# A convolution block with a Fourier enhancement: the projection in fp16 halves, two chunks behind, and convolution output loaded for two chunks at once

**Profile.** The page is one execution under the profiler, slowest core; times in us unless marked ns, Lnnn a source line. Parts: engine busy times, 40 slices in busy tenths (PEclk is TensorE's granted clock), DMA queues, the critical chain, the costliest instruction groups (busy, mean ns, idle before and its releaser), DMA issues.

```text
span 4704.1 us, 104236 instructions
## 1 busy us (share of the span) xinstructions
PE 4087.3 (87%) x31008; PEld 2867.8 (61%) x31008; DVE 2856.0 (61%) x5691; ACT 2562.5 (54%) x4265; POOL 1473.6 (31%) x1416
## 2 busy tenths in 40 slices
PE   7789979899788997989979899799997899887972
PEld 4676657666575655756567565675666666576650
DVE  5872479625795257942679327892369823797233
ACT  5674457545575455744657446564456654665420
POOL 1345113350143502434024440335303252133510
PEclk9899999999899998999989999899998999999985
DMA  5369639995499945998469984699747997389949
GB/s 165 116 211 335 227 109 323 335 327 183 130 329 331 322 165 153 336 334 291 165 184 332 328 291 142 209 341 327 260 145 239 330 336 243 118 283 326 331 139 299
DMA packets 869381, 1186.41 MB, mean 252 GB/s; under 512 B 122622, under 2 KB 519343, under 8 KB 869072
## 3 DMA queue, kind: packets, MB, share of 16 engines
q1 hardware_dynamic: 819920, 1144.61, 73.0%
q0 software_dynamic: 49152, 37.87, 3.7%
HBM read 666.27 MB, written 478.15 MB: 243 GB/s over the span
## 4 chain that ended last, share of the span: by engine, by line
PE 52%; DVE 25%; issue 12%; DMA 3%; SPq 3%; ACT 2%; DVEq 1%; POOL 0%; ACTq 0%; POOLq 0%
PE ps L1336 21%; DVE work L890 9%; PE ps L1346 9%; PE ps L1195 5%; DVE work L895 4%; PE ps L1283 3%; DVE xr L914 3%; PE ps L1179 3%; DVE work L741 2%; PE ps L1184 2%; PE ps L1202 2%; DMA out<-xr 1%; SPq L378 1%; PE ps L1191 1%; ACT side L592 1%
## 5 line engine op out<-in xcount | busy, mean ns | idle before, releaser
L1283 PE MATMUL ps<-work,arena 128*128 128x384 f16 x3072 | 1044.2, 340 | 124.9 <-DVE work L895 49.8
L946 DVE SCALAR_TENSOR_TENSOR yst<-ps,xr 128x512 f32<-128x512 f32 x512 | 330.0, 686 | 1089.9 <-PE ps L1336 1086.6
L495 POOL DMA_DIRECT2D ends<-arena x384 | 210.2, 550 | 2049.3 <-DVE arena L750 1216.7
L1336 PE MATMUL ps<-work,pwh 128*128 128x512 f16 x3072 | 755.8, 383 | 99.3 <-issue 99.1
L1283 PE MATMUL ps<-work,side 128*128 128x224 f16 x3072 | 804.6, 262 | 3.1 <-ACT side L592 1.7
L1283 PE MATMUL ps<-work,ends 128*128 128x192 f16 x3072 | 762.7, 248 | 0.0
L890 DVE TENSOR_TENSOR work<-work,k_mask 128x2304 f16<-128x2304 f16 x512 | 692.0, 1351 | 4.1 <-PE ps L1283 0.4
L1283 PEld LDWEIGHTS ps<-work,arena 128*128 (+1 forms) x3072 | 442.4, 144 | 261.7 <-issue 235.0
L530 POOL TENSOR_TENSOR work<-work 128x1536 f16<-128x1536 f32 x128 | 397.0, 3102 | 649.8 <-ACT work L645 649.8
L1336 PEld LDWEIGHTS ps<-work,pwh 128*128 128x128 f16 x3072 | 303.9, 105 | 413.8 <-issue 115.1
L1346 PEld LDWEIGHTS ps<-k_winT,yst 128*128 128x128 f32 x4096 | 496.8, 192 | 35.7
(11 more groups left out here) (198 smaller groups left out, 6659.2 us busy)
## 6 DMA issues: line engine op xcount, KB each, us to landing
xr<-in_x SPq DMA_DIRECT2D x512, 512.0 KB, 7.2
block_out<-yst SPq DMA_DIRECT2D x256, 512.0 KB, 5.7
xr<-block_out SPq DMA_DIRECT2D x256, 512.0 KB, 6.0
out<-xr SPq DMA_DIRECT2D x256, 512.0 KB, 5.1
conv_out<-work SPq DMA_DIRECT2D x512, 192.0 KB, 4.9
conv_out<-yst SPq DMA_DIRECT2D x512, 192.0 KB, 4.7
arena<-conv_out SPq DMA_DIRECT2D x128, 768.0 KB, 8.1
work<-conv_out SPq DMA_DIRECT2D x120, 768.0 KB, 7.7
```

The source lines that it names most:

```text
L946: ins = V.scalar_tensor_tensor(out=yst[g][:, h, :], in0=ps[2 * g + h][:, :], scalar=1.0 / (PW1_SCALE * PW_SCALE), in1=xr[s][:, h, :], op0= ...
L1283: return T.matmul(out, lhs, rhs, start=start, stop=stop, skip_group_check=True)
L1336: mm = T.matmul(ps[2 * g + h][:, :], w[:, q, h * P:(h + 1) * P], parts[d][:, 2 - q if g else q], start=(i == 0 and q == 0), stop=(i == 2 a ...
```

**Timings so far.**

| what | value |
|---|---|
| median of three runs | 4698.91 us (4696.85 to 4700.07) |
| the profiled execution's own time | 4705.87 us |
| span of its profile, granted TensorE clock | 4704.1 us, 0.939 of full |
| TensorE products / weight loads busy | 4087.3 us (87%) / 2867.8 us (61%) |
| VectorE / ScalarE / GpSimd busy | 2856.0 us (61%) / 2562.5 us (54%) / 1473.6 us (31%) |
| moved by DMA | 1186.41 MB, mean 252 GB/s |
| stage D, from issue to landing (medians) | x 7.2 us, convolution output 8.1 and 7.7 us, store of yst 5.7 us |

**Task.**

```python
fused = jnp.concatenate(outs, axis=1)                     # outs: depthwise 3x3, 5x5, 7x7 of 128 channels
sel_pw = pw_w[:, :3 * k]
out = jnp.einsum('bchw,oc->bohw', fused, sel_pw) + pw_b[None, :, None, None]
x = out + residual                                        # block output, layer 0
...
x_proj = jnp.einsum('bchw,mc->bmhw', x, w_in)             # layer 1: 256 channels to 16 maps
f = jnp.fft.fftshift(jnp.fft.fft2(x_proj, norm='ortho'), axes=(-2, -1))
...                                                       # angles with most energy, gain per frequency
x_enh = jnp.fft.ifft2(jnp.fft.ifftshift(f_enh, axes=(-2, -1)), norm='ortho').real
out = x + jnp.einsum('bmhw,cm->bchw', x_enh, w_out)
```

**Change tried.** The projection is made of fp16 products: block output is split into a high half (ScalarE) and a low half (VectorE), in four buffers that lie in the arena; w_in, times 64, is split the same way, and the inverse of 64 is folded into the first Fourier table. For each chunk there are eight products of the high half with 32 columns (high and low of w_in) and eight of the low half with 16 columns, all in one accumulation group; VectorE then sums the two column groups. The projection of chunk c stands inside the pointwise products of chunk c+2, after the first six. The convolution's output is loaded for two chunks by one transfer, in runs of 1536 bytes in place of 768, into two buffers of twice the size; the first buffer is in the arena. The early load before stage D brings two chunks in place of one. The new tile `win` is filled once at the start.

```diff
@@ -115,7 +117,7 @@
 
         G = ROWS * OUT3
         work3 = sb("work3", [P, 8 * G], F16)
-        gl = [w[:, 2 * G * g:2 * G * (g + 1)].bitcast(F32) for w in (work3, arena) for g in range(2)]
+        gl = [w[:, 0:4 * G].bitcast(F32).rearrange("p (x h f) -> p x h f", x=NTX, h=2) for w in (arena, work3)]
         gh = [work3[:, 4 * G + G * g:4 * G + G * (g + 1)] for g in range(2)]
         glo = [work3[:, 6 * G + G * g:6 * G + G * (g + 1)] for g in range(2)]
         f2 = work3[:, 0:4 * MP].bitcast(F32).rearrange("p (r m u) -> p r m u", r=2, m=M)
...
@@ -123,6 +125,8 @@
         t3 = 8 * G - 2 * VCH * TCH
         toep = [w.rearrange("p (h c f) -> p h c f", h=2, c=VCH) for w in (work2[:, 0:2 * VCH * TCH], work3[:, t3:8 * G])]
         EARLY = P - 16
+        y_hl = [[arena[:, 4 * G + (2 * h + g) * KH * CHUNK:4 * G + (2 * h + g + 1) * KH * CHUNK].rearrange("p (h x) -> p h x", h=KH)
+                 for g in range(2)] for h in range(2)]
         assert t3 >= 2 * G and CR == VCH
         FC = 2 * KH * HID
         fc1T = work3[:, 4 * MP:4 * MP + FC].bitcast(F32).rearrange("p (h o) -> p h o", h=KH)
...
@@ -400,7 +408,7 @@
                         for s in range(GST):
                             sp.wait_ge(g_out[s], n * GI + 16 * (EARLY // GST + 1))
                             sp.sem_inc(passed["sp"], 1)
-                        sp.dma_start(gl[0].rearrange("p (x f) -> p x f", x=NTX)[0:EARLY], g_dram[0:EARLY, :, 0, 0, :])\
+                        sp.dma_start(gl[0][0:EARLY], g_dram[0:EARLY, :, 0, :, :])\
                             .then_inc(g_early, 16)
                 if mix:
                     mix_group(n, J4 - 1, 3, False, False)
...
@@ -417,15 +425,16 @@
                 sp.sem_inc(passed["sp"], 1)
 
                 def load_d(j, s):
-                    load_g(j, s)
+                    if s % 2 == 0:
+                        load_g(j, s // 2)
                     load_x(n, 2, j, s)
 
-                def load_g(j, s, free=True):
+                def load_g(j, i, free=True):
                     if free:
-                        sp.wait_ge(glo_done, n * NCH + j * 4 + (s + 1 + C2 - 4))
+                        sp.wait_ge(glo_done, n * NCH + j * 4 + (2 * i + 2 + C2 - 4))
                         sp.sem_inc(passed["sp"], 1)
-                    sp.dma_start(gl[s].rearrange("p (x f) -> p x f", x=NTX),
-                                 g_dram[:, :, bass.ds(j * 2 + s // 2, 1), s % 2, :].rearrange("c x y f -> c x (y f)")).then_inc(g_in[s], 16)
+                    sp.dma_start(gl[i], g_dram[:, :, bass.ds(j * 2 + i, 1), :, :].rearrange("c x y h f -> c x (y h) f"))\
+                        .then_inc(g_in[i], 16)
 
                 def store_y(j, s):
                     sp.wait_ge(x_used, n * XQ + j * 4 + (s + 1 + 2 * NCH + CX))
...
@@ -433,14 +442,12 @@
                     sp.dma_start(y_dram[:, :, bass.ds((j * 4 + s) * CHUNK, CHUNK)].rearrange("h p x -> p h x"),
                                  yst[s % 2]).then_inc(y_out[s % 2], 16)
 
-                sp.dma_start(gl[0].rearrange("p (x f) -> p x f", x=NTX)[EARLY:P], g_dram[EARLY:P, :, 0, 0, :])\
-                    .then_inc(g_in[0], 16)
-                load_x(n, 2, 0, 0)
-                for s in range(1, 3):
-                    load_g(0, s, False)
+                sp.dma_start(gl[0][EARLY:P], g_dram[EARLY:P, :, 0, :, :]).then_inc(g_in[0], 16)
+                for s in range(2):
                     load_x(n, 2, 0, s)
-                load_g(0, 3, False)
-                load_x(n, 2, 0, 3)
+                load_g(0, 1, False)
+                for s in range(2, 4):
+                    load_x(n, 2, 0, s)
                 store_y(0, 0)
                 for s in range(1, 4):
                     load_d(1, s - 1)
...
@@ -527,7 +534,7 @@
                 with pool.Fori(0, J4) as j:
                     for s in range(4):
                         pool.wait_ge(gh_done, n * NCH + j * 4 + (s + 1))
-                        PL.tensor_tensor(glo[s % 2], gl[s], gh[s % 2], ALU.subtract).then_inc(glo_done, 1)
+                        PL.tensor_tensor(tiles(glo[s % 2]), gl[s // 2][:, :, s % 2, :], tiles(gh[s % 2]), ALU.subtract).then_inc(glo_done, 1)
 
             with pool.Fori(0, B) as n:
                 phase_c(n)
...
@@ -635,18 +642,39 @@
 
             def phase_d(n):
 
+                def convert(j, s):
+                    act.wait_ge(g_in[s // 2], n * (16 * J4) + j * 16 + 16)
+                    act.wait_ge(pw_ready, n * NCH + j * 4 + (s + 1))
+                    S.copy(tiles(gh[s % 2]), gl[s // 2][:, :, s % 2, :]).then_inc(gh_done, 1)
+
+                def high_block(j, s):
+                    act.wait_ge(x_used, n * XQ + j * 4 + (s + 1 + CX + 2 * NCH))
+                    act.wait_ge(xp_ready, n * NCH + j * 4 + (s + 1))
+                    S.copy(y_hl[0][s % 2], yst[s % 2]).then_inc(yh_done, 1)
+
+                def add_bias(j, s):
+                    act.wait_ge(x_in[s], n * XI + j * 16 + (2 * XI1 + 16))
+                    act.sem_inc(passed["act"], 1)
+                    for h in range(KH):
+                        S.activation(xr[s][:, h, :], xr[s][:, h, :], ACT.Identity,
+                                     bias=k["pwb"][:, h:h + 1]).then_inc(xb_done, 1)
+
                 act.wait_ge(g_early, n * 16 + 16)
                 act.sem_inc(passed["act"], 1)
-                with act.Fori(0, J4) as j:
+                for s in range(2):
+                    convert(0, s)
+                    add_bias(0, s)
+                for s in range(2, 4):
+                    convert(0, s)
+                    high_block(0, s - 2)
+                    add_bias(0, s)
+                with act.Fori(1, J4) as j:
                     for s in range(4):
-                        g = s % 2
-                        act.wait_ge(g_in[s], n * (16 * NCH // 4) + j * 16 + 16)
-                        act.wait_ge(pw_ready, n * NCH + j * 4 + (s + 1))
-                        S.copy(gh[g], gl[s]).then_inc(gh_done, 1)
-                        act.wait_ge(x_in[s], n * XI + j * 16 + (2 * XI1 + 16))
-                        for h in range(KH):
-                            S.activation(xr[s][:, h, :], xr[s][:, h, :], ACT.Identity,
-                                         bias=k["pwb"][:, h:h + 1]).then_inc(xb_done, 1)
+                        convert(j, s)
+                        high_block(j + (s - 2) // 4, (s - 2) % 4)
+                        add_bias(j, s)
+                for s in range(2, 4):
+                    high_block(J4 - 1, s)
 
             def phase_e1(n):
                 for g in range(0, 4, 2):
...
@@ -710,10 +738,13 @@
...
+            V.tensor_scalar(win[:, :, 0:M], k["winT"][:], WIN_SCALE, None, ALU.mult).then_inc(setup, 1)
+            dve.wait_ge(setup, SETUP - 6)
+            V.scalar_tensor_tensor(out=win[:, :, M:2 * M], in0=k["winT"][:], scalar=WIN_SCALE, in1=win[:, :, 0:M],
+                                   op0=ALU.mult, op1=ALU.subtract).then_inc(setup, 1)
...
...
@@ -941,28 +972,34 @@
                     dve.wait_ge(pw_ready, n * NCH + j * 4 + (s + 1 + C2))
                     dve.wait_ge(xb_done, n * (KH * NCH) + j * 8 + KH * (s + 1))
                     dve.wait_ge(y_out[g], n * YI + j * 32 + 16 * (s // 2 + 1))
-                    dve.wait_ge(xp_ready, n * NCH + j * 4 + (s + 1))
                     for h in range(KH):
                         ins = V.scalar_tensor_tensor(out=yst[g][:, h, :], in0=ps[2 * g + h][:, :], scalar=1.0 / (PW1_SCALE * PW_SCALE),
                                                      in1=xr[s][:, h, :], op0=ALU.mult, op1=ALU.add)
                     ins.then_inc(x_used, 1)
 
+                def low_block(j, s):
+                    dve.wait_ge(yh_done, n * NCH + j * 4 + (s + 1))
+                    V.tensor_tensor(y_hl[1][s % 2], yst[s % 2], y_hl[0][s % 2], ALU.subtract).then_inc(yl_done, 1)
+
                 def project_out(j, s):
                     dve.wait_ge(xp_ready, n * NCH + j * 4 + (s + 1 + C2))
-                    V.tensor_copy(xproj[:, :, bass.ds((j * 4 + s) * ROWS, ROWS)].rearrange("p m y -> p y m"),
-                                  ps[4 + s % 2][:, 0:ROWS * M].rearrange("p (y m) -> p y m", y=ROWS)).then_inc(xp_out, 1)
-
-                for s in range(4, GST):
-                    dve.wait_ge(g_out[s], n * GI + 16 * (P // GST + 1))
-                    dve.sem_inc(passed["dve"], 1)
-                block_sum(0, 0)
-                with dve.Fori(0, J4 - 1) as j:
+                    V.tensor_reduce(xproj[:, :, bass.ds((j * 4 + s) * ROWS, ROWS)].rearrange("p m y -> p y m"),
+                                    ps[4 + s % 2][:, 0:ROWS * 2 * M].rearrange("p (y t m) -> p y m t", y=ROWS, t=2),
+                                    AX.X, ALU.add).then_inc(xp_out, 1)
+
+                for s in range(2):
+                    block_sum(0, s)
+                    low_block(0, s)
+                for s in range(2, 4):
+                    block_sum(0, s)
+                    project_out(0, s - 2)
```

(59 more changed lines are left out.)

**Effect.** New time over old: 1.0071, so slower.

| | before | after |
|---|---|---|
| median | 4697.88 us (4 runs, 4691.78 to 4700.07) | 4727.64 us (4 runs, 4722.95 to 4735.79) |
| ratio to before | | 1.0071, 95% interval 1.0059 to 1.0083 |
| span of the profile, granted clock | 4704.1 us, 0.939 | 4725.1 us, 0.924 |
| TensorE products busy | 4087.3 us | 3838.3 us |
| VectorE / ScalarE busy | 2856.0 / 2562.5 us | 3437.8 / 2807.6 us |

A forecast was written before the change was run, and what follows sets the result against it. The prediction took the DMA transfers as the bound once TensorE's projection got cheaper: 4699 - 64 (stage) + 12 (image ends) - 5 (start with two chunks loaded) = 4642 us, with a range of 4575 to 4708 us.

The forecast's parts named there:

- The projection gets cheaper: Projection on TensorE: 16 fp16 products take about 0.85 us a chunk instead of 1.69, so TensorE needs 4.75 us a chunk.
- After that the transfers are the bound: Block output and projection stage: 1.835 MB a chunk at about 341 GB/s takes 5.37 us, longer than TensorE's 4.75 us.
- Two-chunk loads are harmless, and longer runs may help a little more: Convolution output loads: longer runs bring 5.37 to 5.33 us a chunk, so the stage saves 0.25 us x 256 = 64 us.
- VectorE gains 2 x 0.69 us and does not set the pace: Low-half subtraction: VectorE gains 2 x 0.69 us, reaching about 3.1 us a chunk, and does not set the pace.
- The early load of two chunks returns 5 us: Start of the stage: two chunks already loaded return about 5 us in all.
- The end of each image grows by 12 us in all: After the last block sum, high half, low half and projection add about 1.5 us x 8 = 12 us.
- The way to slower that was named: Block output store, queued behind 1536 KB loads, lands in 10 us: about 4760 us; slower at all had chance 0.15.

**Why the prediction was wrong.**

The kernel took 4727.6 us, 0.7% more than before (ratio 1.0071, 1.0059 to 1.0083), where 4642 us had been forecast. The main cause is that the convolution's output for two chunks comes in one transfer, so that the first chunk counts as landed only with the second. With each such load split into two transfers of one chunk, and the buffers and the early load as in the change, the kernel took 4597.1 us; and single-chunk loads in pairs took 4584.2 us, but 4722.9 us when ScalarE had to wait for both of a pair before converting the first. Of the 85 us between forecast and result, 45 lie in the stage that forms block output and projection, which got 18.5 us shorter and not 64, and 35 in the gap between the convolution's last product and that stage's first, which got 30 us longer and not 5 shorter.

- **The projection gets cheaper (forecast 1.69 to 0.85 us a chunk).** Right in kind, and too cautious: it took 0.60 us in the chain of waits. At the full clock TensorE's own work fell to 3.89 + 0.60 = 4.49 us a chunk. With the projection changed alone the kernel took 4647.6 us, 51 us less than before.
- **After that the transfers are the bound, at 341 GB/s (5.37 us a chunk).** This step failed. The rate had been read from stretches in which TensorE or VectorE set the pace, and a rate that was reached is no ceiling. The same bytes moved at 365 GB/s (5.02 us a chunk) once the loads were split. In the change they moved at only 335 GB/s on average (1.835 MB in 5.48 us), and leaving out 14% of the bytes shortened the stage by 54 us of 1403, not by 14%. With the projection alone changed the stage took 5.30 us a chunk, close to the 5.33 of the forecast, but that is luck: the same bytes took 5.07 us when the single-chunk loads were issued in pairs.
- **Two-chunk loads are harmless, and longer runs may help a little more.** This is the step that turned the sign. The sum gave 0.25 us a chunk for the stage; it was 0.07 (0.03 of the difference is that the sum began at 5.58 us a chunk, where the stage before took 5.55). In one round that the timeline shows, a two-chunk buffer took 23.3 us for four chunks: 10.1 us from issue to the first conversion, 8.7 us of use, and 4.5 us until the load, behind a store that waits for a block sum, was issued again. With split loads the first part is 6.8 us. The merged transfer lands 9.7 us after its issue (median), and only then is its first chunk converted; of two transfers issued together the first lands after 7.1 us and the second after 9.5. Waiting for both of a pair cost 139 us. DMA: Bandwidth & Descriptors in the Trainium skill says (Why a DMA increments its semaphore by 16 and not by 1) that only the full 16 tells that all the data has landed. The trace agrees: ScalarE waits for the 16, and in that round it began 10.1 us after the issue.
- **VectorE gains 2 x 0.69 us and does not set the pace.** This missed a wait: the subtraction took 2.42 us on average over the kernel, between 1.22 and 3.30 us. In 240 of 256 chunks it started while a subtraction of GpSimd ran, and ended 1.08 us (median) after GpSimd's end; the other 16 took 1.22 us, less than the 1.38 of the forecast. It is in the loop, since ScalarE's wait for a load delays the high half, then the low half, the block sum and the store; with half of the subtraction left out the kernel took 4662.1 us. The row that the forecast took for it reads one operand from PSUM, this one reads two from SBUF.
- **The early load of two chunks returns 5 us.** The opposite: it stands ahead of the convolution's last stores, which open the stage, and the gap grew by 30 us over eight images. With one chunk loaded early again the gap fell by 23 us, and 22 of them came back in the stage, so this part can't be had by that alone. With each large load split, the early load unchanged, the gap fell by 14 us; how the two causes share it was not taken apart.
- **The end of each image grows by 12 us in all.** It grew by 8.1.
- **The way to slower that was named**, a store of block output landing in 10 us, did not happen: the median was 5.8 us in the stage of the second image. The late landing was that of the large loads.

What stays open: why loads in pairs beat loads of one chunk at a time by 63 us (4584.2 against 4647.6 us). The second load of a pair is issued one store earlier than alone, which gives a reason, but no run isolated it. What runs of 1536 bytes are worth by themselves was not tried either, as a run of that length holds both chunks.

**What to carry to other kernels.**

A reader that waits for a transfer waits for all of it (9.7 us here, where a first chunk by itself landed after 7.1), so merging the loads of two work items moves the first item's start to the second's arrival. Issue them together and let them land separately: here that was worth 131 us against the merged load (4597.1 against 4727.6 us). A rate reached in a stretch where an engine set the pace is a floor of what the transfers can do; before it is used as a bound, look which engine was full there. And a cheaper engine pays only as far as the loop of load, use and release behind it goes round faster: add that loop up from the timeline, the stores in the issuing queue's order included.

**What the runs showed of the hardware.**

VectorE and GpSimd held each other up. In the change's timeline GpSimd's subtraction runs from 1007.49 to 1010.59 us; VectorE's, of two operands in SBUF, starts at 1008.39 and ends at 1011.66, that is 1.07 us after GpSimd's end. GpSimd's next, at 1011.03, takes 3.60 us instead of 3.10. So it is throughout the change: 240 of VectorE's 256 subtractions start under one of GpSimd's and end 1.08 us after its end (median; all between 1.07 and 1.09), and the 16 others take 1.22 us. With half of the columns left out the ends lie 0.55 us behind, and those that start alone take 0.69 us. SBUF — State Buffer in the Trainium skill (who interferes with whom) says that a VectorE instruction with two inputs in SBUF contends with a GpSimd instruction that reads SBUF, and that whoever comes second waits for the first; the trace agrees.

A single packet's time hardly depends on the length of its run beyond the bytes: in the stage from 941 us on the median packet took 36 ns for 768 bytes (before), and 65 ns for 1536 and 84 ns for 2048 (after). A chunk's 1024 packets of 768 bytes are 36.9 us of DMA engine time by these medians, and 512 of 1536 bytes 33.3 us, spread over 16 engines: 0.22 us a chunk, in favour of the longer runs, and small beside the 0.46 us a chunk between 5.48 and 5.02 us that the merged transfer cost.

From 941 to 1000 us the granted clock was 1.00 of full speed before, 0.94 with the change, and 1.00 with the loads split; its mean over the stage of all images was 0.99, 0.94 and 0.98. In the change it fell after a pause: TensorE had waited 2.81 us for the low half until 1011.81, and from 1012.50 to 1015.70 us the clock was 0.50 of full (1.2 GHz in place of 2.4), then 1.00 again. Six pointwise products in that spell, and six after it:

```profile
1012.21 2.54 PE L1375 MATMUL ps<-work,pwl 128*128 128x512 f16 x6
...
1018.18 1.46 PE L1375 MATMUL ps<-work,pwl 128*128 128x512 f16 x6
```

This is part of what the merged transfer cost. In the stage of all images TensorE's products cover 1192 us with the change and 1149 us with the loads split, and its pauses 214 and 138 us; of the 118 us between the two stages about 76 are pauses and about 43 are products that took longer. No run set the slower clock apart from the waits that came before it.
